# Graph attention, mix and feed-forward in one program: another order of work before the edge loop

## The chip, the cores and the metric

One core of one Trainium2 chip. Its engines run at the same time and meet at semaphores: TensorE (PE, with its weight loads as PEld), VectorE (DVE), ScalarE (ACT), GpSimd (POOL) and SyncE (SP). SP, ACT and POOL issue transfers to 16 shared DMA engines. The metric is the device time of one launch in microseconds; lower is better.

## The reference, cut to what matters

6250 nodes of 256 features, 100000 edges sorted by destination. `xn` is the layer norm of `x`; three parts follow.

```python
hh = (xn @ W).reshape(n, 8, 32)
scores = leaky_relu(s_src[src] + s_dst[dst], 0.2)      # per edge and head
e = exp(scores - segment_max(scores, dst)[dst])
out = segment_sum(hh[src] * (e / denom[dst]), dst)     # graph attention
out = elu(layernorm(out + xn) * gamma + beta)
h = relu(batchnorm(conv1d(logmap0(proj(xn)), w_qkv)))  # mix, first step
...                                                    # mix: k, v, q products, w_res
x = x + out + fx
x = x + ffn(layernorm(x))                              # for the top half of the rows
```

The batch norm's mean and variance run over all nodes. They are made from the covariance of the 256 inputs and the weights, so that scale and offset are known before the first output of `w_qkv`.

## The kernel before, in words

The kernel has an opening, an edge loop of 13 turns in which the mix runs along, and a last part with the feed-forward. The order on each engine is written out by hand; what an engine waits for stands in semaphores. The class `Opening` holds the first part, `Mix` the mix.

**Edges.** The edge list is cut into 16 streams of 50 windows with 127 new edges each. A step of the loop takes 16 windows: POOL gathers one table row per edge (16 indirect transfers, line 1779), PE, DVE and ACT weigh and sum them. The ring has four slots, one per step in flight. The loop's first instruction on DVE is the one-hot of line 1817.

**Projection** (`Opening.tensor`, `project`, line 884, and `Opening.scalar`, `rows`, lines 765 and 767). 52 tiles of 128 nodes in 13 blocks of four. SP loads a block of the transposed input (`xT`, four buffers), PE multiplies it with the folded weights into four PSUM banks, ACT scales the rows into `trow` (two buffers of four tiles) and stores them to `table_d` (line 772). Block i may be written only when the store of block i-2 has landed; `load_xT(i)` waits until block i-4 is projected. After each block ACT also normalises two rows of `xn` (line 777).

**Boundary windows.** Where a tile of 128 destination nodes begins inside a window, that window gets an extra sum of destination scores. There are 48 such boundaries in three groups of 16. SP loads their windows by register (`boundary_windows`, line 320) between the input loads: group 2 first, then 1, and group 0 after the mask is stored. `extra_hot` (656, DVE) builds a group's one-hot, `extra_parts` (836, PE) takes 16 small matmuls, `extra_sum` (665 to 667, DVE) adds the three parts. `EXTRA` gives the order of the groups. Then `turn_extras` (845) turns the sums and `add_extras` (858) spreads them over all windows in 16 matmuls of 400 columns through banks 3, 6 and 7, which ACT copies into `sde` (`act_extras`, 826).

**Marks.** POOL gathers 50 rows of marks in five groups of ten (`gather_marks`, 376); DVE compares each group (`compare`, 601 to 606), and `sum_rows` (611 to 621) and `end_rows` (628 to 638) make row numbers from them. Gathers from group 3 of the edge loop on wait for the last of them (`rows_set`).

**Mix, opening part.** `dve_rows` (1048) and `pe_rows` (1131) run over 49 row tiles and sum their outer products. `pe_sums` (1143, 1147), `dve_cov`, `pe_cov` (1154), `pe_cw` (1165), `dve_prod` (1091) and `pe_bn` (1176 variances, 1178 means) follow as one chain to `bn_set` in `dve_bn`. Then the first mix block passes `w_qkv` in six chunks (`pe_in`, 1271; `act_in`, 1409; `act_square`, 1419), DVE adds the squares (`add_square`, 1567), and `pe_sum_a` (1297) sums them over rows. In that order the first four chunks are each followed by four of `add_extras`.

Of the kernel before, what the change touches and what calls it, by code (L numbers as in the profile page):

```python
# [19 lines left out]
P = 128  # L20
N = 6250
D = 256
# [35 lines left out]
EXTRA = (2, 1, 0)  # L58
# [137 lines left out]
class Opening:  # L196
# [7 lines left out]
    def __init__(self, nc, sem, L, MIX):  # L204
# [39 lines left out]
        area.at = X_AT  # L244
        self.onehot = area.take(7, P)
        self.xsumT = area.take(H, P)
        assert area.at <= X_AT + NC * P
# [22 lines left out]
        self.xT = [area.take(KD, BLK * P) for _ in range(4)]  # L270
        self.trow = area.take(2 * BLK, TAB)
# [3 lines left out]
        self.xT_in = [Count(sem(f"xT_in{j}"), 1, 16) for j in range(4)]  # L275
# [9 lines left out]
        self.stored = [Count(sem(f"rows_stored{j}"), 1, 16) for j in range(2)]  # L285
# [6 lines left out]
    def sync(self, sp):  # L292
# [14 lines left out]
        def load_xT(i):  # L307

            if i >= 4:
                self.proj_ready.wait(sp, i - 4, BLK)  # L310
            c = slice(i * BLK * P, (i + 1) * BLK * P)
            sp.dma_start(self.xT[i % 4], A["xT"].rearrange("(k p) n -> p k n", p=P)[:, :, c]).then_inc(self.xT_in[i % 4].sem, 16)
# [20 lines left out]
        load_xT(3)  # L333
# [3 lines left out]
        for i in range(4, 8):  # L337
            load_xT(i)
            boundary_windows(2 * NC + 4 * (i - 4))
        sp.wait_ge(self.index_set, self.PACK)  # L340
        for i in range(8, 12):
            load_xT(i)
            boundary_windows(NC + 4 * (i - 8))
# [333 lines left out]
    def vector(self, v, ch, st, parts):  # L677
# [29 lines left out]
        self.ranks(v, ch)  # L707
        self.row_scale(v, ch, 2)
        ch.do(vec.tensor_tensor(L["sc"][:, 0, :], L["sc"][:, 0, :], L["sc"][:, 3, :], ALU.mult))
        vec.tensor_tensor(L["sc"][:, 0, :], L["sc"][:, 0, :], L["sc"][:, 3, :], ALU.mult).then_inc(self.scaled, 1)  # L710
        self.masks(v, ch)
        v.wait_ge(self.scaled, 7)
        self.norms(v, ch)
        self.end_tables(v, ch)
# [9 lines left out]
        MIX.dve_rows(v, ch, 7)  # L724
        self.extra_hot(v, ch, 0, st)
        for b in range(8, 10):
            MIX.dve_rows(v, ch, b)
        self.extra_sum(v, ch, 0, parts)
        self.extra_hot(v, ch, 1, st)
        for b in range(10, NB):  # L730
# [12 lines left out]
    def scalar(self, s):  # L743
# [12 lines left out]
        def rows(i, u):  # L756
# [3 lines left out]
            if u == 0 and i > 1:  # L760
                self.stored[i % 2].wait(s, i // 2 - 1, 1)
# [3 lines left out]
            act(trow[:, i % 2 * BLK + u, :].rearrange("p (h r) -> p h r", r=ROW)[:, :, 0:HD + 1],  # L765
# [3 lines left out]
        def store(i):  # L769
# [3 lines left out]
                        trow[:, i % 2 * BLK:i % 2 * BLK + BLK, :]).then_inc(self.stored[i % 2].sem, 16)  # L773
# [30 lines left out]
        MIX.act_rows(s, 0)  # L804
        MIX.act_start(s)
        MIX.act_turn(s, 0)
# [4 lines left out]
        for j in range(2):  # L811
            self.stored[j].wait(s, (NB - 1 - j) // 2, 1)
        s.wait_ge(MIX.bn_set, 1)
        for n in range(QC):
            MIX.act_in(s, 0, n)
            MIX.act_square(s, 0, n)
            if n < 4:
                self.act_extras(s, range(4 * n, 4 * n + 4))

    def act_extras(self, s, ms):  # L820

        by_head = self.L["sde"][:, :].rearrange("p (t h) -> p t h", h=H)
        for m in ms:
# [3 lines left out]
                                      self.L["pb"][(3, 6, 7)[m % 3]][:, 0:NTL // 2], ACT.Copy).then_inc(self.sde_out, 1)  # L827
# [12 lines left out]
    def turn_extras(self, pe):  # L840
# [7 lines left out]
        pe.wait_ge(self.index_set, self.STEPS)  # L848
        pe.wait_ge(self.sde_out, 2)

    def add_extras(self, pe, ms):

        cols = self.onehot.rearrange("p a b -> p (a b)")
        for m in ms:
            h, half = m // 2, m % 2
            if m >= 3:
                pe.wait_ge(self.sde_out, 2 + m - 2)
            self.nc.tensor.matmul(self.L["pb"][(3, 6, 7)[m % 3]][:, 0:NTL // 2], self.xsumT[0:NX, h, :],
                                  cols[0:NX, half * (NTL // 2):(half + 1) * (NTL // 2)], start=True, stop=True).then_inc(self.sde_mm, 1)

    def tensor(self, pe, st, X):
# [16 lines left out]
        def project(i):  # L878

            self.xT_in[i % 4].wait(pe, i // 4, 1)  # L880
# [1739 lines left out]
```

## Time and profile before

| | us |
|---|---|
| median of 3 runs | 1842.98 |
| the runs | 1841.03 to 1844.25 |
| the profiled execution | 1841.24 |
| its span | 1839.5 |
| DVE busy in it | 1511.4 |
| PE busy in it | 1496.0 |
| POOL busy in it | 1070.5 |
| ACT busy in it | 993.7 |

The span goes from the first to the last instruction. A busy share is a mean over stages: the opening takes the first 231 us, the edge loop runs to some 1400 us, the feed-forward to the end. A time in a row of the timeline counts from the start of the span. A row can stand for several instructions: a matmul in f32 shows as two records.

### The profile page before, as it was taken

How to read it: one execution, taken by the hardware profiler on the slowest of the kernel's cores; microseconds unless marked ns; L12 is line 12 of the kernel's file. 1: busy time of each engine (PE TensorE's matmuls, PEld its weight loads, DVE VectorE, ACT ScalarE, POOL GpSimd, SP SyncE). 2: the span in 40 equal slices, each digit the busy share in tenths (PEclk: the TensorE clock that was granted, in tenths of full speed). 3: DMA queues.
4: the chain of work that ended last, by engine and by line, in shares of the span. 5: the costliest groups of instructions: out<-in, count | busy, mean ns of one | idle time of the engine just before them, and what ended most of it. 6: DMA issues, size and time to landing. Idle time of an engine off the chain costs nothing. (4 is left out here: it accounts for less than half of the span.)

```text
span 1839.5 us, 24778 instructions
## 1 busy us (share of the span) xinstructions
PE 1496.0 (81%) x5862; PEld 987.5 (54%) x5863; DVE 1511.4 (82%) x2804; ACT 993.7 (54%) x2197; POOL 1070.5 (58%) x960
## 2 busy tenths in 40 slices
PE   4577877888888888888888888888883499999998
PEld 3466345555545554555555555555552265656576
DVE  7356479898989898989898989898985898998977
ACT  2461644656565656565656565656464345455542
POOL 1325737777777777777777777777711764131300
PEclk9898879999999999999999999999987699999999
DMA  9753436676767676767676767676734331011104
GB/s 288 226 151 93 83 120 208 218 254 222 254 211 254 219 251 204 256 213 255 203 252 217 253 202 250 217 253 212 245 126 169 108 107 58 24 46 46 35 1 143
DMA packets 134381, 328.56 MB, mean 179 GB/s; under 512 B 27934, under 2 KB 89022, under 8 KB 127918
## 3 DMA queue, kind: packets, MB, share of 16 engines
q0 software_dynamic: 42384, 121.60, 22.7%
q10 hardware_dynamic: 21038, 125.88, 18.4%
q1 hardware_dynamic: 70896, 80.34, 13.8%
q8 instruction: 26, 0.43, 0.1%
q14 instruction: 37, 0.30, 0.1%
HBM read 193.80 MB, written 133.12 MB: 178 GB/s over the span
## 5 line engine op out<-in xcount | busy, mean ns | idle before, releaser
L1779 POOL DMA_INDIRECT ring<-table_d,src_sb x800 | 875.3, 1094 | 329.3 <-issue 236.9
L2060 PE MATMUL bank<-ring,rS 128*128 128x264 f32 x1600 | 446.0, 422 | 87.5 <-DVE ring L1864 44.1
L2060 PEld LDWEIGHTS bank<-ring,rS 128*128 128x128 f32 x1600 | 309.5, 203 | 235.0 <-issue 153.8
L1961 ACT ACTIVATE ring<-bank 128x264 f32<-128x264 f32 x800 | 302.1, 392 | 182.5 <-PE bank L2060 158.0
L1864 DVE TENSOR_TENSOR ring<-ring,rS 128x1056 f32<-128x1056 f32 x200 | 250.8, 1254 | 1.6 <-ACT rS L1954 1.5
L2535 PE MATMUL bank<-ring,sde 128*128 128x256 f32 x800 | 181.1, 384 | 9.0 <-ACT sde L2474 9.0
L1617 DVE RECIPROCAL r<-r 128x256 f32<-128x256 f32 x104 | 181.9, 1749 | 2.3
L2521 PE MATMUL bank<-sde,ring 128*128 128x512 f32 (+1 forms) x416 | 177.4, 584 | 6.1 <-ACT sde L2474 3.9
L1567 DVE TENSOR_TENSOR r<-r 128x512 f32<-128x512 f32 x169 | 117.0, 692 | 69.5 <-ACT r L1464 32.0
L2535 PEld LDWEIGHTS bank<-ring,sde 128*128 128x128 f32 x800 | 152.5, 193 | 37.1 <-ACT sde L2474 11.3
L1271 PE MATMUL bank<-r,rS 128*128 128x512 f32 x312 | 157.4, 629 | 1.5 <-DVE ring L674 0.7
L1853 DVE TENSOR_TENSOR rS<-iota_f,rank 128x512 f32<-128x512 f32 x200 | 137.8, 689 | 18.3 <-DVE rS L1895 9.0
L2521 PEld LDWEIGHTS bank<-sde,ring 128*128 128x128 f32 x416 | 79.7, 193 | 96.8 <-issue 92.5
L2031 PE MATMUL bank<-sd_nodes,rS 128*128 x800 | 113.3, 181 | 12.9 <-DVE rS L1817 3.9
L1409 ACT ACTIVATE r<-bank,rS 128x512 f32<-128x512 f32 x78 | 60.9, 780 | 98.9 <-PE bank L1271 79.7
L1330 PE MATMUL bank<-rS,r 128*128 128x256 f32 x416 | 105.8, 399 | 6.1 <-DVE r L1621 6.0
L2031 PEld LDWEIGHTS bank<-sd_nodes,rS 128*128 128x128 bf16 x800 | 72.1, 96 | 70.2 <-issue 8.3
L2219 POOL TENSOR_TENSOR ring<-ring,rS 128x1024 f32<-128x1024 f32 x9 | 22.9, 2550 | 136.1 <-ACT ring L2479 136.0
L1271 PEld LDWEIGHTS bank<-r,rS 128*128 128x128 f32 x312 | 60.6, 202 | 61.1 <-issue 57.2
L1330 PEld LDWEIGHTS bank<-rS,r 128*128 128x128 f32 x416 | 80.7, 201 | 19.8 <-DVE r L1621 7.1
L1282 PE MATMUL bank<-r,rS 128*128 128x512 f32 x156 | 78.9, 616 | 14.6 <-ACT r L1435 14.6
L884 PE MATMUL bank<-ring,sde 128*128 128x272 f32 x208 | 58.7, 443 | 30.6 <-ACT ring L767 30.6
(414 smaller groups left out, 2282.4 us busy)
## 6 DMA issues: line engine op xcount, KB each, us to landing
sums_d<-ring ACTq DMA_DIRECT2D x50, 2176.0 KB, 8.3
rS<-rel_dst_d SPq DMA_DIRECT2D x50, 512.0 KB, 3.9
ring<-table_d,src_sb POOLq DMA_INDIRECT x800
table_d<-sde ACTq DMA_DIRECT2D x13, 544.0 KB, 6.5
sde<-xT SPq DMA_DIRECT2D x13, 512.0 KB, 6.8
r<-x SPq DMA_DIRECT2D x13, 512.0 KB, 10.8
fx_d<-r ACTq DMA_DIRECT2D x13, 512.0 KB, 7.4
rS<-x SPq DMA_DIRECT2D x12, 512.0 KB, 3.6
```

Source lines behind the costliest of these rows:

```text
L1271: ins = self.nc.tensor.matmul(self.bank(n), self.wq[:, k, n * P:(n + 1) * P], self.hT[:, k, :], start=k == 0, stop=k == 1)
L1330: ins = self.nc.tensor.matmul(self.pb[1 + j // 2][:, (j % 2) * D:(j % 2 + 1) * D], self.ob[:, m, j * P:(j + 1) * P], self.wres[:, m, :], s ...
L1567: self.nc.vector.tensor_tensor(self.sq_sum, self.sq_sum, self.sq[:, m % 2, :], ALU.add).then_inc(added.sem, 1)
L1617: ch.do(self.nc.vector.reciprocal(half, half))
L1779: g_.indirect_dma_start(out=rows[:, q, c, :], out_offset=None, in_=L["table_d"], in_offset=bass.IndirectOffsetOnAxis(ap=src_sb[:, t:t + 1] ...
L1853: vec.tensor_tensor(S[:, u, :, :], iota_f[:, :].unsqueeze(1).to_broadcast([P, 4, P]), rank[:, bass.ds(i * 4 * NC + 4 * k, 4)].unsqueeze(2) ...
L1864: vec.tensor_tensor(m, m, weight[:, 4 * k * H:4 * (k + 1) * H].unsqueeze(2).to_broadcast([P, 4 * H, HD + 1]), ALU.mult).then_inc(msg_ready ...
L1961: act(rows[:, q, c, :].rearrange("p (h r) -> p h r", r=ROW)[:, :, 1:ROW], Z[z_of[q * NC + c]].rearrange("p (h r) -> p h r", h=H), ACT.Copy ...
L2031: ins = mm(X[:, e * 3 * H:(e + 1) * 3 * H], st[:, e, :], L["sd_nodes"][:, bass.ds(nts[e], 1), :], start=True, stop=True)
L2060: mm(Z[z_of[n]], S[:, k % 2, e, :], rows[:, q, c, :].rearrange("p (h r) -> p h r", r=ROW)[:, :, 1:ROW], start=True, stop=True)\
L2521: ins = mm(h_bank[m % 4][:, 0:w], w1[:, k, m * P:(m + 1) * P], xT[:, k, 0:w], start=k == 0, stop=k == 1)
L2535: ins = mm(pb[4 + j % 2][:, 0:D], h1[:, m, j * P:(j + 1) * P], w2[:, m, :], start=m == 0, stop=m == HC - 1)
```

## The change

- `trow` gets three buffers instead of two, `xT` three instead of four. A block now waits for the store of block i-3, a load for the projection of block i-3.
- The boundary groups come in the order 1, 2, 0. Group 1 is built before the rows, group 2 after the fourth block of rows, group 0 after the eighth. The score split is moved from after block 6 to after block 1.
- POOL gathers the third group of marks right after the second. The first edge gather waits for the first boundary group alone, no longer for two.
- `compare` 0 moves from the rows to after the covariance, 1 to after the product, 2 to after the batch norm.
- The extras are turned after the last block of rows and spread in pieces of 2, 2, 4, 4 and 4 matmuls between the links of the bn chain, through banks 0 and 4; no extras stand between the input chunks. `onehot` and `xsumT` lie in `rS` now, where boundary group 0 was.
- The means (`pe_means`) are taken ahead of the covariance.
- `masks` and `end_tables` go ahead of the third group of row scales on DVE, `compare` 3 one add later, and `sum_rows` into the loop's first turn, ahead of `end_rows`.

```diff
-EXTRA = (2, 1, 0)
+EXTRA = (1, 2, 0)
...
-        self.xT = [area.take(KD, BLK * P) for _ in range(4)]
-        self.trow = area.take(2 * BLK, TAB)
+        self.xT = [area.take(KD, BLK * P) for _ in range(3)]
+        self.trow = area.take(3 * BLK, TAB)
...
-            if i >= 4:
-                self.proj_ready.wait(sp, i - 4, BLK)
+            if i >= 3:
+                self.proj_ready.wait(sp, i - 3, BLK)
...
-            if u == 0 and i > 1:
-                self.stored[i % 2].wait(s, i // 2 - 1, 1)
+            if u == 0 and i > 2:
+                self.stored[i % 3].wait(s, i // 3 - 1, 1)
...
+        self.masks(v, ch)
+        self.end_tables(v, ch)
         self.row_scale(v, ch, 2)
...
+        self.extra_hot(v, ch, 0, st)
         MIX.dve_shift(v, ch)
-        for b in range(4):
-            MIX.dve_rows(v, ch, b)
-        self.compare(v, ch, 0)
-        for b in range(4, 7):
+        for b in range(2):
             MIX.dve_rows(v, ch, b)
         self.scores_split(v, ch)
...
+        self.extra_sum(v, ch, 2, parts)
+        self.step_hot(v, ch)
+        for b in range(11, NB):
             MIX.dve_rows(v, ch, b)
         MIX.dve_sums(v, ch)
-        self.extra_sum(v, ch, 1, parts)
-        self.extra_hot(v, ch, 2, st)
         MIX.dve_cov(v, ch)
+        self.compare(v, ch, 0)
+        MIX.dve_prod(v, ch)
         self.compare(v, ch, 1)
-        MIX.dve_prod(v, ch)
-        self.extra_sum(v, ch, 2, parts)
         MIX.dve_bn(v, ch)
-        self.step_hot(v, ch)
...
+        self.act_extras(s, range(0, 8))
+        MIX.act_rows(s, 0)
+        MIX.act_start(s)
+        self.act_extras(s, range(8, 12))
+        MIX.act_turn(s, 0)
+        self.act_extras(s, range(12, 2 * H))
         s.wait_ge(MIX.bn_set, 1)
         for n in range(QC):
             MIX.act_in(s, 0, n)
             MIX.act_square(s, 0, n)
-            if n < 4:
-                self.act_extras(s, range(4 * n, 4 * n + 4))
...
-                                      self.L["pb"][(3, 6, 7)[m % 3]][:, 0:NTL // 2], ACT.Copy).then_inc(self.sde_out, 1)
+                                      self.L["pb"][(0, 4)[m % 2]][:, 0:NTL // 2], ACT.Copy).then_inc(self.sde_out, 1)
...
+        self.turn_extras(pe)
         MIX.pe_sums(pe)
-        self.extra_parts(pe, 1, st, X)
+        pe.wait_ge(self.index_set, self.STEPS)
+        pe.wait_ge(self.sde_out, 2)
+        self.add_extras(pe, range(0, 2))
+        MIX.pe_means(pe)
         MIX.pe_cov(pe)
+        self.add_extras(pe, range(2, 4))
         MIX.pe_cw(pe)
-        self.extra_parts(pe, 2, st, X)
+        self.add_extras(pe, range(4, 8))
         MIX.pe_bn(pe)
+        self.add_extras(pe, range(8, 12))
         MIX.pe_turn(pe, 0)
-        self.turn_extras(pe)
+        self.add_extras(pe, range(12, 2 * H))
         pe.wait_ge(MIX.bn_set, 1)
         for n in range(QC):
             MIX.pe_in(pe, 0, n)
-            if n < 4:
-                self.add_extras(pe, range(4 * n, 4 * n + 4))
...
             O.gather_marks(g_, 1)
+            O.gather_marks(g_, 2)
             g_.wait_ge(O.index_stored, 32)
             MIX.pool_start()
-            O.gather_marks(g_, 2)
...
-            g_.wait_ge(O.x_built, 2)
+            g_.wait_ge(O.x_built, 1)
...
-                if m == 1:
+                if m == 2:
                     O.compare(v, ch, 3)
...
-            O.sum_rows(v, ch)
...
-                            O.end_rows(v, Chain(v, O.late))
+                            late = Chain(v, O.late)
+                            O.sum_rows(v, late)
+                            O.end_rows(v, late)
```

PE from the row sum to the batch norm's sums, before (1143 and 1147 the sums, 836 extra parts, 1154 the covariance's turn, 1165 its product with the weights, 1176 and 1178 variances and means):

```order
L1143 MATMUL bank<-ident,ring 1x128 x2
L1147 MATMUL bank<-ring 128x256
L1147 MATMUL bank<-ring 128x128
L836 MATMUL bank<-sd_nodes,rS 128x24 x16
L1154 MATMUL bank<-ident,ring 128x128
L1165 MATMUL bank<-rS,ring 128x384 x8
L836 MATMUL bank<-sd_nodes,rS 128x24 x16
L1176 MATMUL bank<-ones,ring 128x1 x2
L1178 MATMUL bank<-ring,rS 128x1 x2
```

The same place now (849 the turns of the extras' sums, 860 the extras, 1149 and 1153 the sums, 1160 the turn, 1171 the product, 1181 means, 1189 variances):

```order
L849 MATMUL bank<-ident,ring 48x128 x8
L1149 MATMUL bank<-ident,ring 1x128 x2
L1153 MATMUL bank<-ring 128x256
L1153 MATMUL bank<-ring 128x128
L860 MATMUL bank<-rS 128x400 x2
L1181 MATMUL bank<-ring,rS 128x1 x12
L1160 MATMUL bank<-ident,ring 128x128
L860 MATMUL bank<-rS 128x400 x2
L1171 MATMUL bank<-rS,ring 128x384 x8
L860 MATMUL bank<-rS 128x400 x4
L1189 MATMUL bank<-ones,ring 128x1 x12
L860 MATMUL bank<-rS 128x400 x4
```

The two sets of parts have left this place for the rows, the extras stand in it, and the means are one piece ahead of the turn.

ACT from the last normalised row tiles on, before (1391 the mix's first rows, 1114 the root, 1400 the turned input, 809 the turned sums, 1409 and 1419 an input chunk, 826 the extras):

```order
L777 ACTIVATE r<-r,sc 128x256 x27
L1391 ACTIVATE r<-r,sc 128x256 x4
L1114 ACT_TABLE_LOAD
L1114 ACTIVATE rS<-rS 128x6
L1400 ACTIVATE r<-bank 128x512 x2
L809 ACTIVATE ring<-bank 48x512 x2
L1409 ACTIVATE r<-bank,rS 128x512
L1419 ACTIVATE r<-r 128x512
L826 ACTIVATE sde<-bank 128x400 x4
```

ACT at the same place now (809 and 830 the sums and the extras, 1402 the rows, 1120 the root, 1411 the turned input, 1420 and 1430 a chunk):

```order
L780 ACTIVATE r<-r,sc 128x256 x27
L809 ACTIVATE rS<-bank 48x512 x2
L830 ACTIVATE sde<-bank 128x400 x8
L1402 ACTIVATE r<-r,sc 128x256 x4
L1120 ACT_TABLE_LOAD
L1120 ACTIVATE rS<-rS 128x6
L830 ACTIVATE sde<-bank 128x400 x4
L1411 ACTIVATE r<-bank 128x512 x2
L830 ACTIVATE sde<-bank 128x400 x4
L1420 ACTIVATE r<-bank,rS 128x512
L1430 ACTIVATE r<-r 128x512
```

Eight copies of extras stand ahead of the root and eight between it and the first chunk; the chunks follow one another without a copy.

## Rows read from the trace of the kernel before

**Rows 1.** The page: its first line.
```profile
span 1839.5 us, 24778 instructions
```

**Rows 2.** Timeline of DVE, start of sum rows, loop's first one-hot: start, us, line, operation.
```profile
228.38 0.18 DVE L611 CAST ring<-ring 128x50 int32<-128x50 f32 x1
...
231.03 0.75 DVE L1817 TENSOR_SCALAR rS<-rS,pcol 128x2048 bf16<-128x2048 bf16 x1
```

**Rows 3.** Stretches: us, each engine's busy us (records), clock, DMA share, GB/s.
```profile
40.00:65.00 25.00, 13.15 (x49) 9.81 (x48) 15.24 (x59) 8.96 (x30) 19.21 (x20) 0.86 0.81 222
65.00:85.00 20.00, 14.52 (x55) 10.87 (x54) 2.13 (x7) 10.72 (x35) 0.19 (x1) 0.91 0.70 198
...
258.00:300.00 42.00, 33.15 (x125) 20.77 (x125) 40.27 (x61) 21.18 (x51) 23.69 (x21) 0.92 0.60 197
184.80:216.50 31.70, 28.86 (x56) 11.06 (x56) 10.38 (x11) 21.03 (x30) 24.48 (x24) 0.84 0.46 75
```

**Rows 4.** Line 765, its idle time before: releaser, us, times.
```profile
  DMA table_d<-sde: 37.3, 9
```

**Rows 5.** Timeline of PE, projection blocks 3 and 12; in brackets idle before and releaser.
```profile
44.55 3.91 PE L884 MATMUL bank<-ring,sde 128*128 128x272 f32 x16 [1.29 <-ACT ring L767]
...
112.00 5.59 PE L884 MATMUL bank<-ring,sde 128*128 128x272 f32 x16 [3.71 <-ACT ring L767]
```

**Rows 6.** Timeline, ACT and PE: ACT's first mix rows, turns, input chunks, extras.
```profile
158.85 2.07 ACT L1391 ACTIVATE r<-r,sc 128x256 f32<-128x256 f32 x4 [23.36 <-DMA r<-x]
...
182.16 1.91 PE L845 MATMUL bank<-ident,ring 128*48 128x128 f32 x8
...
184.80 1.96 PE L1271 MATMUL bank<-r,rS 128*128 128x512 f32 x4 [0.73 <-DVE ring L674]
...
186.69 2.28 PE L858 MATMUL bank<-ring 48*128 48x400 f32 x6
...
188.22 3.05 ACT L826 ACTIVATE sde<-bank 128x400 f32<-128x400 f32 x4
...
195.36 3.46 PE L1271 MATMUL bank<-r,rS 128*128 128x512 f32 x4
...
216.54 1.05 PE L1297 MATMUL bank<-ones,r 128*128 128x1 f32 x8 [2.32 <-DVE r L1567]
```

**Rows 7.** DMA, 0 to 140 us: queue share; issues, KB each, us to landing.
```profile
q0 software_dynamic: 960, 1.97, 8.1%
...
table_d<-sde ACTq DMA_DIRECT2D x13, 544.0 KB, 6.5
sde<-xT SPq DMA_DIRECT2D x13, 512.0 KB, 6.8
```

**Rows 8.** Timeline of SP: the longest issue of four boundary windows.
```profile
49.38 5.72 SPq L320 DMA_DIRECT2D ring<-windows  x4
```

**Rows 9.** Timeline, PE and DVE: rows and bn chain.
```profile
130.65 8.15 PE L1131 MATMUL bank<-ring 128*128 128x257 f32 x48 [2.33 <-DVE ring L1048]
...
156.96 0.60 PE L1143 MATMUL bank<-ident,ring 128*1 128x128 f32 x4 [0.32 <-DVE ring L1063]
...
164.09 0.47 PE L1154 MATMUL bank<-ident,ring 128*128 128x128 f32 x1 [4.29 <-DVE ring L1079]
...
164.95 4.17 PE L1165 MATMUL bank<-rS,ring 128*128 128x384 f32 x8 [0.39 <-DVE ring L1082]
...
167.19 1.49 DVE L606 TENSOR_REDUCE ring<-rS 128x10 f32<-128x1280 f32 x1
...
169.86 2.85 PE L1165 MATMUL bank<-rS,ring 128*128 128x384 f32 x8 [0.75 <-DVE ring L1091]
...
173.83 0.61 PE L1176 MATMUL bank<-ones,ring 128*128 128x1 f32 x4 [0.72 <-DVE ring L1091]
...
180.60 0.16 DVE L1101 TENSOR_SCALAR rS<-bank 128x6 f32<-128x6 f32 x1 [5.52 <-PE bank L1178]
```

**Rows 10.** Timeline of POOL: the first gather of window group 3.
```profile
270.21 1.15 POOL L1779 DMA_INDIRECT ring<-table_d,src_sb  x1 [26.24 <-DVE node_row L638]
```

More of the change, by code:

```diff
@@ L284, in __init__ @@
         self.proj_ready, self.proj_out = Count(sem("proj_ready"), BLK), Count(sem("proj_out"), BLK)
-        self.stored = [Count(sem(f"rows_stored{j}"), 1, 16) for j in range(2)]
+        self.stored = [Count(sem(f"rows_stored{j}"), 1, 16) for j in range(3)]
         self.written = sem("written")
@@ L336, in sync @@
         sp.wait_ge(self.index_set, self.TAU)
-        for i in range(4, 8):
+        for i in range(3, 7):
             load_xT(i)
-            boundary_windows(2 * NC + 4 * (i - 4))
+            boundary_windows(2 * NC + 4 * (i - 3))
         sp.wait_ge(self.index_set, self.PACK)
-        for i in range(8, 12):
+        for i in range(7, 11):
             load_xT(i)
-            boundary_windows(NC + 4 * (i - 8))
+            boundary_windows(NC + 4 * (i - 7))
+        load_xT(11)
         load_xT(12)
@@ L729, in vector @@
         self.extra_hot(v, ch, 1, st)
-        for b in range(10, NB):
+        for b in range(4, 8):
+            MIX.dve_rows(v, ch, b)
+        self.extra_sum(v, ch, 1, parts)
+        self.extra_hot(v, ch, 2, st)
+        for b in range(8, 11):
+            MIX.dve_rows(v, ch, b)
+        self.extra_sum(v, ch, 2, parts)
+        self.step_hot(v, ch)
+        for b in range(11, NB):
             MIX.dve_rows(v, ch, b)
         MIX.dve_sums(v, ch)
-        self.extra_sum(v, ch, 1, parts)
-        self.extra_hot(v, ch, 2, st)
         MIX.dve_cov(v, ch)
+        self.compare(v, ch, 0)
+        MIX.dve_prod(v, ch)
         self.compare(v, ch, 1)
-        MIX.dve_prod(v, ch)
-        self.extra_sum(v, ch, 2, parts)
         MIX.dve_bn(v, ch)
-        self.step_hot(v, ch)
         self.compare(v, ch, 2)
@@ L810, in scalar @@
                 .then_inc(self.sde_out, 1)
-        for j in range(2):
-            self.stored[j].wait(s, (NB - 1 - j) // 2, 1)
+        for j in range(3):
+            self.stored[j].wait(s, (NB - 1 - j) // 3, 1)
+        self.act_extras(s, range(0, 8))
[4 more added lines that the diff above has]
+        self.act_extras(s, range(12, 2 * H))
         s.wait_ge(MIX.bn_set, 1)
@@ L878, in project @@
         def project(i):
-            self.xT_in[i % 4].wait(pe, i // 4, 1)
+            self.xT_in[i % 3].wait(pe, i // 3, 1)
             for u in range(BLK):
@@ L1726, in _ @@
             load_x(0)
-            sp.wait_ge(O.x_built, 3)
+            sp.wait_ge(O.sde_mm, 2 + 2 * H)
             load_dst(0)
@@ L1784, in _ @@
             O.gather_marks(g_, 1)
+            O.gather_marks(g_, 2)
             g_.wait_ge(O.index_stored, 32)
             MIX.pool_start()
-            O.gather_marks(g_, 2)
-            for j in range(2):
-                O.stored[j].wait(g_, (NB - 1 - j) // 2, 1)
+            for j in range(3):
+                O.stored[j].wait(g_, (NB - 1 - j) // 3, 1)
             g_.wait_ge(O.written, 32)
-            g_.wait_ge(O.x_built, 2)
+            g_.wait_ge(O.x_built, 1)
             gather(0)
```

57 lines of the change are left out of this document (26 added, 31 removed).

## The prediction

> **What bounds the kernel now.** I read the page first. The program takes 1839.5 us of span [rows 1] in a profiled execution of 1841.24 us, so 1.7 us lie outside; the median of the runs is 1842.98 us, and I move that median by the change in span. Everything that the diff touches lies in the opening, before the edge loop. The opening ends for this purpose where DVE builds the loop's first one-hot, at 231.03 us [rows 2], since from there on the loop body is the same code with one hook longer. In the loop DVE is busy 40.27 of 42 us just after that [rows 3], so nothing there waits for a fixed moment, and a loop that starts earlier should end as much earlier. I then read the waits and the timeline of the opening. It has three stages.
>
> Stage one, the projection: ACT turns PSUM rows into table rows and stores them, in 13 blocks of four tiles. ACT waits 37.3 us in 9 places for an earlier store to land before it may write one of the two buffers again [rows 4]. PE begins block 3 at 44.55 and block 12 at 112.00, 7.49 us per block, and needs 3.91 us of the one at 2.4 GHz and 5.59 of the other, slower clocked [rows 5]. Stage two, the rows and the chain to the batch norm's scales: PE and DVE in turn. Stage three, the six input chunks of the first mix block: they start at 184.80 and their row sums at 216.54 [rows 6], 31.7 us, because four sets of four "extras" matmuls and four 0.76 us ACT copies (3.05 for four) stand between chunks [rows 6].
>
> **The projection.** With three row buffers block i waits for the store of block i-3 instead of i-2. A store lands 6.5 us after issue [rows 7], so that ring allows a block every 3.3 us and stops binding. What is late next: the DMA engines, and the ring of turned input, cut from four to three.
>
> The engines: from 65 to 85 us they are 0.70 busy while 55 of PE's records pass, 16 a block [rows 3]: 3.44 blocks, so 14.0/3.44 = 4.1 us of full DMA per block. The first stage gives the same with the marks taken off: 30 gathers cost 8.1% of 140 us [rows 7], 0.38 each, and 0.81 x 25 less 20 x 0.38 over 49/16 blocks is again 4.1. The third group's ten gathers now follow the second at once, so one gather per 1.25 us (0.30 of the engines) runs from 40 to about 78 us instead of to 65. At 0.95 busy a block takes 4.1/(0.95 - 0.30) = 6.3 us until 78, and from block 3's start at 44.5 that is 5.3 blocks. The other 3.7 blocks I put at 5.5 us, between 4.1/0.95 = 4.3 and the observed 5.8 (20/3.44), near PE's 5.59. Block 12 then starts at 98 instead of 112.00 [rows 5]: 14 us earlier. Bounds: with the engines no busier than 0.81 early and 5.8 us late, 105.8, so 6 earlier; with full engines and 4.3 late, 92.2, so 20 earlier.
> The Trainium skill speaks against taking this whole: "Trainium Kernel Development and Optimization", Key Constraints, says that transfers issued from SP, ACT and POOL all run on the same 16 DMA engines and interleave. By that rule a third buffer only helps up to full engines, which is the limit just used; if they count as full at 0.81 already, the lower bound holds. The trace agrees in that stores and loads land late exactly where gathers run.
>
> The input ring: a load may go out when project(i-3) has ended, behind up to 5.72 us of SP issuing boundary windows [rows 8], and lands in 6.8 us [rows 7]. Two block periods cover it when a period is over (5.72 + 6.8)/2 = 6.3, and mostly SP is quicker. That costs nothing beyond the 5.5 to 6.3 taken. Group 1 of the windows is now built first, before the rows, in DVE's wait for PE; group 0, loaded last, is wanted some 20 us later than the rows' start, and that covers its later issue (the store of the masks stands behind load 12, which waits a block longer).
>
> **Rows and bn chain,** each on the clock of before. In the rows the first compare goes out, which left PE idle 2.33 us [rows 9]; one more one-hot with its sum and two more sets of 16 small matmuls come in. I take +0.5 us, from -2.3 to +2.3. Then:
> - the eight turns of the sums (1.91 us [rows 6]) now stand before the row sum of 156.96 [rows 9], which itself waited 0.3: +1.5.
> - hot group and third sum leave the gap of 4.29 us ahead of the covariance's turn at 164.09 [rows 9], but two extras (2.28 us for three, 0.76 each [rows 6]) and twelve mean matmuls fill it. From 173.83 to 180.60 are 24 equal tiny matmuls [rows 9], so twelve are 3.4 and the fill is 4.9: +0.1.
> - two extras after the turn, over a wait of 0.4 us to the next matmul at 164.95: +1.0.
> - compare 0 takes compare 1's place beside 4.17 us of PE, where that ended at 168.68, 3.9 us after the copy that follows the turn [rows 9]: 0. Compare 1 goes into DVE's wait for the bn sums, 3.9 of 6.8 us: 0; without that cover it would cost 3.9.
> - four extras ahead of the bn sums, two of them paced by ACT's 0.76 copy: 3.2, where 1.1 passed between the product's matmuls (169.86 + 2.85) and 173.83 [rows 9], +2.1; the means gone from there: -3.4.
> - ACT now runs extras, its 2.07 us of rows [rows 6] and a table load before the root: +0.6.
> - from bn sums to the first chunk 4.2 us (180.60 to 184.80). Now eight extras with one turn between: 0.9 to the root, then matmul, copy, matmul at ACT's pace and eight turns like those of 1.91: 8.4. +4.2.
> Sum +6.6 us, bounds 0 and +12 (every copy exposed).
>
> **The chunks.** Twelve matmuls without a break: six pairs of 1.96 us [rows 6] are 11.8, then the last chunk's two ACT passes, an add and compare 3, which delays the last adds by about 1: 15.4 us instead of 31.7, -16.3. At the half clock a pair takes 3.46 [rows 6]: 20.8 plus 3.6 is 24.4, only -7.3. The granted clock is 0.84 over this stretch [rows 3], 1.2 GHz in parts of it, after PE's tiny matmuls and gaps; a PE that never pauses ran at 2.4 GHz from 184.80, and I take that.
> Sum_rows, eleven small DVE ops from 228.38 to 231.03 [rows 2], leaves the path: -2.65. It returns in the loop's first hook, where DVE is busy 0.96 of the time [rows 3]: +2.65. Gather 3 at 270.21 [rows 10] still waits for it and keeps its place against DVE. The transfer of the first gather starts earlier and frees POOL; marks 3 wait for compare 0 instead, about 168, take 12.5 us and land well before compare 3 wants them.
>
> Sum: -14 + 6.6 - 16.3 = -23.7, so 1842.98 - 23.7 = 1819.3 us, taken as 1819.5.
>
> **Rivals.**
> A, the DMA engines cap the projection. For it: 0.81 busy already with two buffers, and now more gathers. Against: even while the marks were gathered a fifth of the engines' time was free. Worth 6 instead of 14 us: 1827.
> B, the extras only move: each of 16 pairs is exposed in the chain (+12) and the chunks go at the half clock (-7.3). For: ACT's copy at 0.76 is on PE's heels with two banks instead of three. Then the chain gives +4.7 and the projection alone remains: 1842.98 - 14 + 4.7 = 1833.7.
> C, the head start is lost: the loop waits for something fixed, such as rows_set for gather 3. For: POOL is idle 26.24 us before 270.21 [rows 10]. Against: what it waits for is DVE's own work, which moves along. 1843.
> D, slower: the input ring of three. SP has one queue, so load i+1 stands behind four windows of load i, and a load that lands late holds PE two blocks on. Period = (5.72 + landing)/2. It decides once it is over 9 us, landing 12.2, nearly twice the 6.8 of now; with landing 14 it is 9.9, block 12 starts at 44.5 + 9 x 9.9 = 133.4, 21.4 late, less the 9.7 of the chain: 1842.98 + 11.7 = 1854.7. Against: 6.8 was measured with the engines at 0.81.
>
> **How the numbers follow.** The forecast 0.64, its own range 1811 to 1828; A 0.15, B 0.10, C 0.04, D 0.03, and 0.04 for both halves at their best, -20 and the chain at -16.3 + 0 = -36.3, 1806.7. The range 1806 to 1832 leaves out part of B and all of C and D. A difference of 0.2%, 3.7 us, is what this kernel's measurement can tell. Faster: forecast, best, A, B = 0.93; same 0.04 (C); slower 0.03 (D).
>
> **What would show it.** Right: ACT's waits on landing stores shrink to a third, block 12 of the projection starts near 98 us, the share of DMA passes 0.9 between 45 and 78; input chunks run in some 15 us; first loop one-hot near 205 (231 - 23.7 - 2.65), and the distance from there to the end grows by no more than 3 us. Wrong: PE waits for turned input instead of ACT for stores (D), the chunks at 3.5 us a pair (B), an unchanged time at which gather 3 starts (C).

## The result, and the profile after

The changed kernel takes 1823.88 us, median of 4 runs (1823.39 to 1825.74), beside 1842.01 (1838.12 to 1844.25, 4 runs) for the kernel before: ratio 0.9906, 95% interval 0.9887 to 0.9925. That is 18.1 us faster; 1819.5 had been forecast, in a range of 1806 to 1832. The changed kernel was timed again in a later session and gave 1828.72 (1820.19 to 1834.13, 6 runs), ratio 0.9923 (0.9893 to 0.9953), 14.2 us faster. So two sessions of one kernel stand 3 us apart by their ratios (4.8 by their medians), and so may two kernels that are equal. The profiled execution took 1825.74, 15.5 less than that of before.

The first lines of the page:

```profile
span 1824.0 us, 24781 instructions
```

The projection. First the idle time of the copies of table rows (line 768, which was 765), against [rows 4], then TensorE's timeline for some of the blocks (start, us, in brackets the idle time before and what ended it), against [rows 5]:

```profile
  PE bank L886: 21.4, 23
  DMA table_d<-sde: 1.3, 1
```

```profile
34.23 11.24 PE L886 MATMUL bank<-ring,sde 128*128 128x272 f32 x48 [2.53 <-ACT ring L770]
47.38 3.93 PE L886 MATMUL bank<-ring,sde 128*128 128x272 f32 x16 [1.90 <-DMA sde<-xT]
53.96 5.53 PE L886 MATMUL bank<-ring,sde 128*128 128x272 f32 x16 [2.65 <-DMA sde<-xT]
...
95.80 3.83 PE L886 MATMUL bank<-ring,sde 128*128 128x272 f32 x16
```

ScalarE's 37.3 us of waiting for stores are down to 1.3. It waits for TensorE now (21.4 us), and TensorE, which waited for ScalarE's copies before, waits for turned input. Blocks 1 to 3 run unbroken ("x48" is three blocks), where before block 3 began only at 44.55 [rows 5]; block 4 starts at 47.38 and block 12 at 95.80 instead of 112.00. The DMA engines tell why it is no sooner, by stretches as in [rows 3], and by issues as in [rows 7]:

```profile
40.00:65.00 25.00, 14.93 (x56) 11.16 (x55) 21.84 (x82) 13.34 (x41) 19.35 (x19) 0.91 0.90 241
65.00:85.00 20.00, 17.60 (x65) 13.76 (x66) 6.08 (x28) 11.58 (x35) 11.01 (x12) 0.85 0.97 264
```

```profile
table_d<-sde ACTq DMA_DIRECT2D x13, 544.0 KB, 8.5
sde<-xT SPq DMA_DIRECT2D x13, 512.0 KB, 10.7
```

The share is 0.97 where it was 0.70, and a load of turned input lands 10.7 us after its issue instead of 6.8. These are medians: the loads of blocks 6 and 7, issued at 47.97 and 55.10, took 17.7 and 16.8 us.

The chain to the first chunk, the chunks and the mixing stage, TensorE's timeline, against [rows 6, 9]. L860 are the extras, L1181 the means, L1189 the bn sums, L1282 the chunks:

```profile
138.03 0.60 PE L1149 MATMUL bank<-ident,ring 128*1 128x128 f32 x4
139.46 0.92 PE L1153 MATMUL bank<-ring 1*128 1x256 f32 x4 [0.84 <-DVE ring L1075]
140.31 1.61 PE L860 MATMUL bank<-rS 48*128 48x400 f32 x4
141.85 4.67 PE L1181 MATMUL bank<-ring,rS 128*128 128x1 f32 x24
146.38 0.45 PE L1160 MATMUL bank<-ident,ring 128*128 128x128 f32 x1
146.76 3.03 PE L860 MATMUL bank<-rS 48*128 48x400 f32 x4
149.72 4.35 PE L1171 MATMUL bank<-rS,ring 128*128 128x384 f32 x8
154.82 2.85 PE L1171 MATMUL bank<-rS,ring 128*128 128x384 f32 x8 [0.75 <-DVE ring L1097]
157.60 1.61 PE L860 MATMUL bank<-rS 48*128 48x400 f32 x4
159.52 1.66 PE L860 MATMUL bank<-rS 48*128 48x400 f32 x4 [0.31 <-ACT sde L830]
161.12 3.56 PE L1189 MATMUL bank<-ones,ring 128*128 128x1 f32 x24
164.60 5.71 PE L860 MATMUL bank<-rS 48*128 48x400 f32 x8
170.25 1.97 PE L1272 MATMUL bank<-ident,r 128*128 128x128 f32 x8
172.15 5.71 PE L860 MATMUL bank<-rS 48*128 48x400 f32 x8
177.78 13.40 PE L1282 MATMUL bank<-r,rS 128*128 128x512 f32 x24
195.37 1.86 PE L1308 MATMUL bank<-ones,r 128*128 128x1 f32 x8 [4.19 <-DVE r L1578]
```

Two extras are one row "x4": 1.61 us at 157.60, and 3.03 for the same at 146.76, as the clock goes. The last two fours of extras take 5.71 us each. The chunks run without a break.

The first one-hot of the edge loop, and the first wide compare behind the loop's first hook, both on VectorE:

```profile
208.74 0.75 DVE L1828 TENSOR_SCALAR rS<-rS,pcol 128x2048 bf16<-128x2048 bf16 x1
...
243.62 1.79 DVE L630 TENSOR_TENSOR ring<-r 128x1568 f32<-128x1568 f32 x1
```

Before they stood at 231.03 [rows 2] and 263.10. I call the second place the scores. Between them the difference shrinks from 22.3 to 19.5 us. GpSimd's gather 3 starts at 250.73 instead of 270.21 [rows 10], also 19.5 earlier.

### The profile page after: what moved, and what is told of

Read it like the earlier page. It is cut to its first block and busy times, and to the rows that moved or that the text cites. A ratio compares the mean times of both kernels' runs of the same rounds, so it can differ in the third digit from the quotient of the medians.

```text
span 1824.0 us, 24781 instructions
## 1 busy us (share of the span) xinstructions
PE 1498.2 (82%) x5862; PEld 988.7 (54%) x5863; DVE 1514.0 (83%) x2804; ACT 995.5 (55%) x2197; POOL 1079.8 (59%) x960
## 3 DMA queue, kind: packets, MB, share of 16 engines
q1 hardware_dynamic: 70896, 80.34, 13.9%
## 5 line engine op out<-in xcount | busy, mean ns | idle before, releaser
L2072 PE MATMUL bank<-ring,rS 128*128 128x264 f32 x1600 | 436.4, 415 | 89.8 <-DVE ring L1875 42.0
L2072 PEld LDWEIGHTS bank<-ring,rS 128*128 128x128 f32 x1600 | 303.1, 199 | 235.0 <-issue 158.1
L1282 PE MATMUL bank<-r,rS 128*128 128x512 f32 x312 | 159.2, 638 | 1.7 <-issue 1.5
L1282 PEld LDWEIGHTS bank<-r,rS 128*128 128x128 f32 x312 | 62.7, 207 | 65.3 <-issue 62.4
L377 POOL DMA_INDIRECT ring<-marks_d,r x50 | 51.8, 1036 | 59.2 <-DVE r L527 27.7
## 6 DMA issues: line engine op xcount, KB each, us to landing
sde<-xT SPq DMA_DIRECT2D x13, 512.0 KB, 10.7
```

The costliest lines, as they stand in the source:

```text
L1282: ins = self.nc.tensor.matmul(self.bank(n), self.wq[:, k, n * P:(n + 1) * P], self.hT[:, k, :], start=k == 0, stop=k == 1)
L2072: mm(Z[z_of[n]], S[:, k % 2, e, :], rows[:, q, c, :].rearrange("p (h r) -> p h r", r=ROW)[:, :, 1:ROW], start=True, stop=True)\
```

## The experiments

Ratios are to the kernel before, run on the same chip in the same session. This table gives start times in the profiled execution of each (us): of block 12, then the stretches from there to the first chunk, to the row sums behind the chunks, to the first one-hot, to the scores, and from the scores to the end of the launch, so that a line adds up to its total.

```
                      block 12  to chunk  to sums  to one-hot  to scores  to the end  total
before                  112.00     72.80    31.74       14.49      32.07     1578.1  1841.24
after                    95.80     81.98    17.59       13.37      34.88     1582.1  1825.74
after, second session    94.53     85.38    17.44       14.02      34.40     1582.3  1828.05
buffers back            108.52     82.07    17.56       13.37      34.81     1582.3  1838.58
buffers alone            94.05     75.77    26.78       14.33      32.50     1584.7  1828.17
extras back              98.69     66.41    37.47       11.83      34.29     1581.7  1830.41
sum_rows back            95.78     83.04    16.54       16.10      32.11     1583.5  1827.06
extras behind            96.19     72.56    16.62       21.25      34.03     1580.5  1821.13
compares early           95.58     81.88    14.12       11.83      34.07     1584.6  1822.05
bn sums wide             95.21     85.42    17.40       13.99      34.37     1582.1  1828.48
both                     95.52     74.74    19.98       18.03      34.71     1581.6  1824.61
two rows, ring three    114.46     83.60    17.52       13.38      34.77     1582.8  1846.52
quarter windows          94.89     84.27    16.97       12.56      34.91     1581.8  1825.39
marks late               94.10     84.22    17.04       12.56      34.94     1581.9  1824.78
```

**The buffers: put back, and alone.** The first is the changed kernel with the old buffers, the second the kernel before with the new ones:

```diff
-        self.xT = [area.take(KD, BLK * P) for _ in range(3)]
-        self.trow = area.take(3 * BLK, TAB)
+        self.xT = [area.take(KD, BLK * P) for _ in range(4)]
+        self.trow = area.take(2 * BLK, TAB)
```

(and the semaphores, waits and loads that count them; for the second kernel the other way round).

> The changed kernel with two buffers for table rows and four for turned input, as before; the order of the boundary groups, the marks and the bn chain stay changed. Theory (the third buffer carries the first loop's gain): the loss in the projection comes back whole, the first projection matmul of block 12 starts again near 112 us instead of 95.8, and the time is 1840 us (1837 to 1843), some 16 above the changed kernel. Rival (the other order of the boundary groups, the ranks and the masks carries it): block 12 stays below 100 us and the time is 1823 to 1829.

> The kernel before with three buffers for table rows and three for turned input, and nothing else of the change. Theory: block 12 near 96 us, and with it the first one-hot of the edge phase 16 us earlier: 1826 us (1823 to 1829). Rival 1 (the gain needs the new order of the groups too): block 12 at 104 or later, 1832 to 1838. Rival 2 (the three input buffers cost more than the third buffer of rows gives): 1840 or more.

Measured: buffers back 1841.63 (10 runs), ratio 0.9995 (0.9975 to 1.0016), which is no change from before; block 12 is at 108.52, 3.5 us sooner than expected. Buffers alone 1827.99 (6 runs), ratio 0.9914 (0.9883 to 0.9946), 15.8 us faster, with block 12 at 94.05. With the old buffers the copies wait for stores again: 27.7 us between 38 and 112 us, where the kernel before has 32.7 in that stretch:

```profile
L768 ACT ACTIVATE sde<-bank,sc 128x264 f32<-128x264 f32 x41 | 20.2, 492 | 35.8 <-DMA table_d<-sde 27.7 <-issue 5.4 <-PE bank L886 2.8
```

So the buffers are enough for nearly all of the gain, and without them the rest of the change measures as nothing. The single traces agree: buffers alone has its scores at 243.43, the changed kernel at 243.62.

**Two row buffers, but the ring of three.** In the changed kernel `trow` and `stored` go back to two, `xT` stays at three.

> The changed kernel with two buffers for table rows, but the ring of three for turned input kept. Theory (only the third buffer of rows gives; the shorter ring costs nothing as long as the copies wait for stores): block 12 between 108 and 112 us, and 1842 us (1840 to 1844), like the kernel with both put back. Rival (the shorter ring costs time of its own): block 12 at 114 or later, 1845 to 1850.

Measured 1837.39 (1830.27 to 1846.52, 10 runs), ratio 0.9977 (0.9958 to 0.9996). That is below the theory's 1840 and far from the rival's 1845. The profiled execution was the slowest of the ten, with block 12 at 114.46, so no trace shows where block 12 stands in a usual one. With two row buffers the shorter ring costs nothing that shows; if anything this kernel is faster than the one with both put back, whose interval overlaps its own. What does show is the spread, 16 us in these ten runs; the changed kernel had 14 in six of its own. Three row buffers beside four for turned input were not run: 4 x 1024 + 3 x 1088 = 7360 elements a partition don't fit into the 6400 of `sde`. Whether the shorter ring costs something once the third row buffer is there stays open.

**Quarter windows.** 24 of the 32 loads of boundary windows cut to a quarter:

```diff
+                w = P // 4 if n >= NC else P
-                             A["windows"][bass.ds(t, 1), :].to_broadcast([P, P])).then_inc(...)
+                             A["windows"][bass.ds(t, 1), 0:w].to_broadcast([P, w])).then_inc(...)
```

> The changed kernel with 24 of its 32 loads of boundary windows cut to their first quarter (16 KB instead of 64 KB each, 1.18 MB less between 45 and 100 us), which is compared four times over; three quarters of those windows are left out of the result. Theory (with the third buffer the projection loop runs at the rate of the DMA engines, 257 to 264 GB/s there): it ends 4.5 us earlier, block 12 at 91 to 92 us, 1819 to 1822. Rival 1 (the wait for turned input is the latency of one load behind a free buffer): block 12 at 95 to 96, 1824 to 1827. Rival 2 (the packets' number counts, not their bytes): the same as rival 1, with the DMA share unchanged.

Measured 1825.39 (5 runs), ratio 0.9924 (0.9897 to 0.9950): no change, block 12 at 94.89. The answers on DMA, of the changed kernel (first fence) and of this one (second), both for 38 to 100 us:

```profile
ring<-windows SPq DMA_DIRECT2D x30, 64.0 KB, 8.0
```

```profile
ring<-windows SPq DMA_DIRECT2D x30, 16.0 KB, 7.3
```

```profile
40.00:65.00 25.00, 19.83 (x79) 15.24 (x79) 22.12 (x83) 17.11 (x53) 19.10 (x19) 0.91 0.95 282
65.00:85.00 20.00, 15.82 (x68) 12.37 (x66) 9.56 (x31) 12.23 (x39) 11.32 (x12) 0.93 0.88 200
```

A window of 16 KB lands 7.3 us after issue, one of 64 KB after 8.0. In the first stretch the engines stay 0.95 busy; in the second 0.88 at 200 GB/s where the changed kernel had 0.97 at 264. The blocks came on faster early (79 records of TensorE against 56): block 10 started at 77.71, where the changed kernel has 86.64. Then the lead was lost at one load:

```profile
77.71 3.85 PE L895 MATMUL bank<-ring,sde 128*128 128x272 f32 x16
87.52 5.81 PE L895 MATMUL bank<-ring,sde 128*128 128x272 f32 x16 [5.95 <-DMA sde<-xT]
```

```profile
75.00:80.00 5.00, 5.00 (x28) 4.24 (x27) 4.09 (x14) 3.84 (x12) 3.76 (x4) 1.00 0.64 96
```

The input of block 11, issued at 73.55, landed 13.9 us later, although the DMA engines were only 0.64 busy at 96 GB/s from 75 to 80. So the end of the loop does not follow the bytes, and the theory's 91 to 92 us is out; but the windows did hold the blocks back in the first half, by 8.9 us up to block 10 in this one trace. Why the last loads land so late is not shown, and the number of packets and the latency of a load are not parted.

**The extras back among the chunks.** Four behind each of the first four chunks and on banks 3, 6 and 7, as before; nothing else of the change is undone.

```diff
-        self.add_extras(pe, range(0, 2))
         MIX.pe_means(pe)
         MIX.pe_cov(pe)
-        self.add_extras(pe, range(2, 4))
         MIX.pe_cw(pe)
-        self.add_extras(pe, range(4, 8))
         MIX.pe_bn(pe)
-        self.add_extras(pe, range(8, 12))
         MIX.pe_turn(pe, 0)
-        self.add_extras(pe, range(12, 2 * H))
...
             MIX.pe_in(pe, 0, n)
+            if n < 4:
+                self.add_extras(pe, range(4 * n, 4 * n + 4))
```

> The changed kernel with its sixteen extras back among the input chunks, four behind each of the first four, on their three banks as before. Theory (the extras only changed places, at a little less cost): the chunks take 31 us again instead of 17.6, and the bn chain loses the extras' time, the first chunk starts 10 to 12 us earlier (near 167 us): 1826 us (1824 to 1828), 2 to 3 above the changed kernel. Rival 1 (they cost the chain as much as they cost the chunks): 1823 to 1824.5. Rival 2 (in the chain they lie beside other work for the most part): 1830 or more.

Measured 1825.44 (6 runs), ratio 0.9897 (0.9865 to 0.9929): not to be told from the changed kernel. In its trace the first chunk starts at 165.10, 12.7 us earlier, and chunks and extras take 37.47 us where the chunks alone take 17.59. For the first 12.6 us of it both ran at the lower clock, and behind that in three pieces of some 3 us each (the fourth row below is at the full clock again):

```profile
165.10 3.75 PE L1278 MATMUL bank<-r,rS 128*128 128x512 f32 x4 [0.78 <-DVE rS L1111]
168.78 5.70 PE L859 MATMUL bank<-rS 48*128 48x400 f32 x8
174.41 3.62 PE L1278 MATMUL bank<-r,rS 128*128 128x512 f32 x4
177.96 3.33 PE L859 MATMUL bank<-rS 48*128 48x400 f32 x8
```

In this one execution the scores come at 248.69, 5.1 us later than in the changed kernel, 2.9 of them from the projection. The times don't bear out a difference. The theory's 2 to 3 us lie within what can't be told, so theory and first rival stand undecided; the second rival (1830 or more) is unlikely, at the very edge of the interval (0.9929 of 1843.5 is 1830.4).

**Sum_rows back ahead of the first one-hot.**

```diff
+            O.sum_rows(v, ch)
             v.wait_ge(O.sde_out, 2 + 2 * H)
             one_hot(0, 0)
...
-                            O.sum_rows(v, late)
```

> The changed kernel with sum_rows ahead of the first one-hot again instead of in the hook of the first slot. Theory (its 2.65 us leave the path ahead of the loop and come back in the hook): the first one-hot starts 2.6 us later, at 211.4 us, and the one behind the hook at 243.4 +- 0.7: no change, 1824 +- 1. Rival (the hook hid it): 1826.5.

Measured 1825.19, ratio 0.9901 (0.9872 to 0.9931). The first one-hot is at 211.46, 2.7 later, the scores at 243.57, 0.05 earlier. Both places are where the theory had them, to 0.2 us: the hook gives nothing away. The time itself lies between theory and rival and can't part them.

**The last eight extras behind the chunks.** Four go behind the chunks, one behind each of the four parts of the mixing stage (on banks 3, 6, 7). SyncE's load of the next rows of `x` also goes ahead of the load for the first one-hot (not shown in the diff):

```diff
-        self.add_extras(pe, range(8, 12))
         MIX.pe_turn(pe, 0)
-        self.add_extras(pe, range(12, 2 * H))
         for n in range(QC):
             MIX.pe_in(pe, 0, n)
+        self.add_extras(pe, range(8, 12))
...
             for p in range(4):
                 MIX.pe_b(pe, 0, p)
+                O.add_extras(pe, range(12 + p, 13 + p))
```

> The changed kernel with its last eight extras moved out of the bn chain: four behind the six input chunks, where TensorE stands idle for 4.19 us until the squares are added, and one behind each of the four parts of the mixing stage that follow. Theory (the eight cost 5.71 us twice on the path): the first chunk starts 10.6 us earlier, near 167 us, the row sums of the squares near 187, the first one-hot near 201: 1816 to 1819 us. Rival 1 (what the opening gains here, the loop takes back): the first one-hot near 201 too, but 1822 to 1825. Rival 2 (the eight are late for the first one-hot): one-hot at 207 or later, 1823 or more.

Measured 1824.72, ratio 0.9904 (0.9879 to 0.9929). The first chunk starts at 168.75, 9.0 us earlier, and the row sums at 185.37, 10 us earlier. Then the first one-hot waits:

```profile
206.62 0.97 DVE L1832 TENSOR_SCALAR rS<-rS,pcol 128x2048 bf16<-128x2048 bf16 x1 [5.82 <-DMA rS<-rel_dst_d]
```

Its input overwrites the extras' one-hot and can be loaded only when the last extra's matmul (200.88, for 0.94 us) is done; SyncE issues the load at 201.84. 2.1 of 10 us are left at the one-hot. My second rival named the price (one-hot near 207) with "late" in it; the cause was the load behind them.

**Compares 3 and 4 ahead of the squares.**

```diff
+            O.compare(v, ch, 3)
+            O.compare(v, ch, 4)
             for m in range(5):
                 MIX.add_square(v, MIX.sqa, MIX.sqa_added, 0, m)
-                if m == 2:
-                    O.compare(v, ch, 3)
```

> The changed kernel with compares 3 and 4 (3.8 us each) ahead of the first addition of squares, where VectorE is idle for 14.67 us, instead of between the additions and between the parts of the mixing stage. Theory (compare 3 holds the last additions by some 2 us, compare 4 the parts by up to 3.8): row sums of the squares at 193.3 instead of 195.37, first one-hot at 203 to 206: 1819 to 1822. Rival (VectorE's compares lie beside ScalarE's copies): one-hot at 208, 1824.

Measured 1823.22, ratio 0.9903 (0.9877 to 0.9928). Row sums at 191.58 and the first one-hot at 203.41, 5.3 us ahead of the changed kernel's; the scores too are 6.1 earlier. Of the 3.8 us at the row sums 1.9 are the theory's some 2 (from the last chunk to the sums it takes 2.3 us instead of 4.2); 1.6 more come from the clock, which came back sooner here, so that the chunks took 11.81 us instead of 13.40. The median doesn't confirm a gain: 5.5 us below the changed kernel of the same session, with intervals that overlap for the most part.

**Wide bn sums.** The 24 records of one column become 32 columns:

```diff
-  matmul(self.pb[5][:, c:c + 1], self.prod[:, k, ...], self.ones[:, 0:1], ...)
+  matmul(self.pb[5][:, 256 + 32 * c:288 + 32 * c], self.prod[:, k, ...], self.ones[:, 0:32], ...)
```

> The changed kernel with the 24 records of variance sums of the bn chain (128 rows by 1 column) made 32 columns wide; the column that is read is the same. Theory (the stretch of one-column matmuls lets the granted clock fall to its lower level just behind it): the eight extras behind it take 3.3 us a four instead of 5.71, the chunks 10.5 instead of 13.4, the first one-hot comes 5 to 8 us earlier: 1816 to 1820. Rival (the clock falls for another reason, the idle places before it or the whole stretch since 100 us): extras 5.71 again and 1824 to 1825.

Measured 1824.76, ratio 0.9903 (0.9874 to 0.9931), in the trace:

```profile
162.20 5.33 PE L1189 MATMUL bank<-ones,ring 128*128 128x32 f32 x24
167.45 5.71 PE L860 MATMUL bank<-rS 48*128 48x400 f32 x8
```

The extras take 5.71 us again, and the time is the rival's. The theory that the one-column sums bring the clock down fell: in this trace the clock was down from 162.0, just ahead of the sums, and in "marks late" below from 159.0, where the sums started at 159.94. The 24 records of the means, 20 us earlier, stayed one column wide.

**Marks late.** The third group of marks is gathered behind the wait for the stored indices again.

> The changed kernel with its third group of marks gathered behind the wait for the stored indices again, as before. Theory (GpSimd waits for the projection's stores anyway, and nothing asks for the third group before 140 us): first one-hot at 208 to 211 and no change, 1824 to 1827. Rival (the group now stands in front of the first gather and delays it): the first gather starts 5 us later, 1829 or more.

Measured 1824.39, ratio 0.9916 (0.9891 to 0.9942), first one-hot 207.92: no change, as the theory says. So the third group beside the second, which the prediction had load the DMA engines until 78 us, was not what held the projection (block 12 at 94.10 here, 94.53 and 95.80 with it).

**Both: extras behind and compares early,** with the last four extras two by two behind the first two parts, so that the one-hot's load is in time; the same exchange of two loads on SyncE.

> The changed kernel with compares 3 and 4 ahead of the first addition of squares, and with its last eight extras out of the bn chain: four behind the input chunks, two behind each of the first two parts of the mixing stage, so that the last is done some 5 us before the load that overwrites their one-hot is wanted. Theory (both gains add, and what the opening gains reaches the end whole): first chunk near 168 us, row sums of the squares 184 to 186, first one-hot 198 to 201, 8 to 10 us ahead of the changed kernel; the rest of the program takes the same 1582 us behind the first scores of the loop: 1816 us (1813 to 1820). Rival (the opening's gain is given back in the loop): first one-hot as early, 1822 to 1826.

Measured 1825.92, ratio 0.9924 (0.9900 to 0.9948). The gains don't add. The first chunk is early, 170.26, but VectorE's timeline shows compare 4 (three wide operations) waiting for its marks until 180.20, and the additions of squares (L1582) behind it:

```profile
180.20 1.49 DVE L602 TENSOR_TENSOR rS<-ring,r 128x1280 f32<-128x1280 f32 x1 [2.36 <-DMA ring<-marks_d,r]
181.73 0.83 DVE L606 TENSOR_SCALAR rS<-rS 128x1280 f32<-128x1280 f32 x1
182.59 1.49 DVE L607 TENSOR_REDUCE ring<-rS 128x10 f32<-128x1280 f32 x1
184.11 2.29 DVE L1582 TENSOR_TENSOR r<-r 128x512 f32<-128x512 f32 x3
```

The squares' buffers fill, ScalarE waits 3.83 us for an addition, the fourth of the moved extras waits 3.25 us for ScalarE, and the row sums start at 190.24 instead of 185.37. Then the clock is down from 190 to 200, and the one-hot stands at 208.27. In "compares early" the compare began at the same time (180.13), but the chunks were late enough for it. Compare 3 alone in front was not run.

## Why the prediction came out right

The time lies in the range because of the projection. The new buffers alone are worth 15.8 us of the 17.3 (by ratio); the rest, to which the sum gave -9.7, is worth little that can be told. The range of 1806 to 1832 was wide enough to hold without it: buffers alone, at 1827.99, lie in it too.

**The projection, -14: the mechanism held, the size was -16.2.** Waits for stores went from 37.3 to 1.3 us, and what came next was the DMA engines and the turned input, as worked out. The DMA share was 0.90 and 0.97, as forecast. With a third buffer blocks 1 to 3 run unbroken, so block 3 starts at about 34.23 + 2 x 3.75 = 41.7, where I had left it at 44.5. From there to block 12 a period took (95.80 - 41.7)/9 = 6.0 us, beside the 53.5/9 = 5.9 of the forecast. That average is near in part by luck: I had 6.3 us a block until 78 and 5.5 behind, and it was 8.0 up to block 6 (65.73) and 5.0 from there on. The third group of marks was gathered in the fast part, so it is not what slowed the blocks, as I had it; without it there ("marks late") it is 7.7 and 4.8.

Rival A is out by block 12 (94 to 99 in every kernel with three row buffers). Rival D's mechanism did bite: TensorE waits for turned input, and two loads took 17.7 and 16.8 us, over D's 12.2, so that block 6 came 11.8 us behind block 5. But it stayed at two loads, and the mean period at 6.0 instead of over 9; by that D's time is out.

**Rows and bn chain, +6.6: measured +9.2** (72.80 to 81.98). By its pieces: block 12 to the row sum's turn -2.7, of which 1.8 is block 12 itself at the full clock, against +2.0 forecast; to the covariance's turn +1.2 for +0.1; to the bn sums +5.0 for +3.1; the bn sums -3.2 for -3.4; and from them to the first chunk +8.9 (4.20 to 13.07) for +4.8. The last step is where it went wrong: eight extras at ScalarE's pace of 0.8 us would take 6.4, but both fours took 5.71, 11.4 in all, at the lower clock (two extras, 1.61 at 157.60, are 2.86 there); the turn between them is the rest. The stretches of TensorE's clock around it:

```profile
155.00:160.00 5.00, 4.69 (x14) 2.22 (x14) 2.52 (x4) 1.43 (x2) 3.78 (x5) 1.00 0.71 54
160.00:165.00 5.00, 5.00 (x29) 4.17 (x28) 2.95 (x8) 4.68 (x8) 3.94 (x4) 0.80 0.35 47
165.00:170.00 5.00, 5.00 (x8) 1.77 (x7) 4.33 (x13) 3.14 (x5) 4.08 (x3) 0.50 0.46 47
170.00:175.00 5.00, 5.00 (x14) 2.92 (x14) 1.25 (x1) 2.98 (x4) 3.77 (x4) 0.50 0.45 45
175.00:180.00 5.00, 5.00 (x8) 1.99 (x8) 0.00 (x0) 2.67 (x3) 3.78 (x4) 0.50 0.52 104
180.00:185.00 5.00, 5.00 (x8) 1.92 (x7) 0.00 (x0) 2.05 (x3) 3.77 (x4) 0.65 0.89 291
185.00:190.00 5.00, 5.00 (x13) 2.28 (x12) 2.07 (x4) 4.07 (x7) 3.96 (x4) 1.00 0.41 111
```

**The chunks, -16.3: measured -14.1** (31.74 to 17.59). The premise "a PE that never pauses ran at 2.4 GHz from 184.80, and I take that" fell for the first 5.7 of the 13.40 us: TensorE is busy 5.00 of 5.00 us from 165 to 185, and the granted clock stays at 1.2 GHz until 183.5. The trace of before spoke against it already, and the pair of 3.46 at 195.36 in [rows 6] with it. Its stretches of 1 us (TensorE's busy time, clock, DMA share, GB/s) show the clock falling while TensorE works on:

```profile
193.00:194.00 1.00, 1.00 (x4) 1.00 0.44 37
195.00:196.00 1.00, 1.00 (x2) 0.50 1.24 66
```

**What the bn part is worth.** The sum gave chain and chunks -9.7 of the 23.7. In the two profiled executions they came to 9.2 - 14.1 = -4.9, and 1.5 of that went in the mixing stage behind them, which was shorter by 1.1 only although sum_rows had left it; the clock was down there too (row sums 1.86 us, 1.05 in [rows 6]). The runs say less still: the changed kernel is 17.3 us faster by its ratio, buffers alone 15.8, and the rest of the change alone 0.9 (from 4.6 faster to 2.9 slower). Two row buffers with the ring of three, which differ from before by that rest and the ring, gave 4.2 (0.7 to 7.7). So I can give it some 1 to 4 us and no sure sign. The mis-sized term is this: the chunks' gain was taken from the 31.7 us of one execution, in which two of the pairs took 3.46 us instead of 1.96 and the last two together 5.14. "Buffers alone", with the same order of work, takes 26.8 for them at the full clock; against that trace the chain costs +6.2 and the chunks give back 9.2.

**Sum_rows: -2.65 and +2.65** held: the stretch from one-hot to scores went from 32.07 to 34.88, and to 32.11 with sum_rows put back.

**The rest of the program.** "A loop that starts earlier should end as much earlier" is borne out by the table's column to the end: 1580.5 to 1584.7 in all kernels but the one before, whose profiled execution has 1578.1. A loop that starts late has no less: with scores at 263.73, as late as before, "two rows, ring three" takes 1582.8. So that one execution of before seems to have been quick behind the opening, and rival C is out: gather 3 moved with the loop. The profiles differ by 15.5 us where the medians differ by 18.1, since the changed kernel was profiled in its slowest run (1825.74) and the one before in one 0.8 us below its median.

Rival B's chain did come near, with 9.2 of its 12 us. Its half clock held for 5.7 us of the chunks only, so they took 17.59 us where it had 24.4; together it had +4.7 where -4.9 was measured.

## What to carry to other kernels

When a buffer count is what waits, give the buffer and look for the next limit in the transfers' landing times, which rose here from 6.8 to 10.7 us as the engines filled. When work is moved out of a slow stretch, split that stretch's time into what the work costs and what the clock cost, because the clock's part need not move with the work. Before filling an engine's idle time with work from elsewhere, ask when its inputs arrive and what is loaded over its operands behind it.

## What the runs showed of the hardware

A fully busy TensorE can stay at 1.2 GHz: 20 us on end in the changed kernel, with matmuls over 48 and over 128 rows. In all nine traces with eight extras between bn sums and first chunk the clock was down through them and came back 2.5 to 5.7 us behind the start of the chunks (read by stretches of 1 us). Without them it was down for 6 us ("extras behind", 166 to 172) and for 13 ("both", 163 to 176), although the two have one order of work on TensorE up to there. What brings it down was not found; the width of the bn sums is not it.

For the 512 KB loads of turned input the median time from issue to landing was 6.8 us in the kernel before, whose engines are 0.81 and 0.70 busy from 40 to 85 us, and 10.7 in the changed kernel with 0.90 and 0.97, single loads up to 17.7. How full the engines are is not all of it: in "quarter windows" one load took 13.9 us with the engines 0.64 busy from 75 to 80.

A broadcast load to 128 partitions, between 38 and 100 us, took nearly as long to land at a quarter of its bytes (7.3 us for 16 KB, 8.0 for 64 KB).
